# A block's products on TensorE: from eight interleaved stretches to two stretches of 128 samples

### Which function is being tuned?

```python
e = jnp.stack([tbl_0[ids[:, 0]], ..., tbl_25[ids[:, 25]]], axis=1)      # (2048, 26, 128)
combined = jnp.concatenate([e, r_dense_x[:, None, :]], axis=1)          # 27 rows each
z = jnp.einsum('bfd,bgd->bfg', combined, combined)[:, TRIU_I, TRIU_J]   # 351 pairs
h = jnp.concatenate([z, r_dense_x], axis=1)
h = jnp.maximum(h @ W_top1 + b_top1, 0.0)       # 479 -> 512
h = jnp.maximum(h @ W_top2 + b_top2, 0.0)       # 512 -> 256
y = h @ W_top3                                  # 256 -> 1
```

### What does the change do?

The products of a block run in two stretches, one for each half of its samples, with 64 samples into each `gram` bank. Layer 1 of the block before runs in whole units (one unit is 128 of the 512 outputs, 4 terms), layer 2 likewise, and they stand between the picks, the transposes of the second half and the two stretches. All four transposes of the second half are now placed behind the picks, and the first two picks of the next block stand around the second stretch. Three units of layer 1 share one PSUM bank, and one uses the bank of layer 2. In the last block the dense terms of its own layer 1 run ahead of layer 3 of the block before. The order of ScalarE's copies follows; the separate order for the last block is dropped.

```diff
@@ -113,7 +113,7 @@
         L1_UNITS, L2_UNITS = H1 // P, H2 // P
 
         def l1_out(b, o):
-            banks = [ring_m[1], ring_m[0], *(ring_t if last_block(b) else (ring_m[1], ring_m[0]))]
+            banks = [ring_m[1], ring_m[0], *ring_t] if last_block(b) else [ring_m[1], mlp, ring_m[1], ring_m[1]]
             return banks[o][:, 0:C]
 
         def l2_out(b, o):
@@ -179,7 +179,8 @@
         ZDMAS = [1, 1, 2]
         STEPS = NT
         Z_STEP = 6
-        TURNS = {1: (0, 0), 3: (0, 1), 5: (0, 2), 7: (0, 3), 8: (1, 0), 9: (1, 1)}
+        TURNS = {2: (0, 0), 4: (0, 1), 6: (0, 2), 8: (0, 3)}
+        TURNS_FIRST = {4: (0, 0), 6: (0, 1), 9: (0, 2), STEPS: (0, 3)}
 
         gathered = [[sem(f"gathered{t}_{u}") for u in range(TU)] for t in range(TL)]
 
@@ -368,28 +369,34 @@
 
         @block.tensor
         def _(pe):
-            def pick_rows(b, j):
-                if j == 0 and not early(b, 1):
-
-                    pe.wait_ge(picked_copied, b * PAIR)
-                if j % 2 == 0 and j >= 4:
-
-                    pe.wait_ge(picked_copied, b * PAIR + j // 2 - 1)
-                if early(b, 1):
-
-                    pe.wait_ge(hi_ready, UNITS_UPTO[j])
-                    pe.wait_ge(lo_ready, UNITS_UPTO[j])
+            def pick_chunks(b, j, first, n):
+                if first == 0:
+                    if j == 0 and not early(b, 1):
+
+                        pe.wait_ge(picked_copied, b * PAIR)
+                    if j % 2 == 0 and j >= 4:
+
+                        pe.wait_ge(picked_copied, b * PAIR + j // 2 - 1)
+                    if early(b, 1):
+
+                        pe.wait_ge(hi_ready, UNITS_UPTO[j])
+                        pe.wait_ge(lo_ready, UNITS_UPTO[j])
                 out = ring_m[(j // 2) % 2][:, (j % 2) * C:(j % 2 + 1) * C]
-                for i, (unit, c, n) in enumerate(TABLE_UNITS):
+                for i, (unit, c, m) in enumerate(TABLE_UNITS):
                     if unit != j:
                         continue
-                    pe.wait_ge(onehot_ready, b * NU + i + 1)
                     chosen = unit_slots(i)
-                    for k in range(c, c + n):
+                    for k in range(max(c, first), min(c + m, first + n)):
+                        if k == c:
+                            pe.wait_ge(onehot_ready, b * NU + i + 1)
                         nc.tensor.matmul(out, tab_hi[0:ROWS, FIRST[j] + k, :], chosen[:, k - c, :], start=(k == 0), stop=False)
                         last = nc.tensor.matmul(out, tab_lo[0:ROWS, FIRST[j] + k, :], chosen[:, k - c, :],
                                                 start=False, stop=(k == CHUNKS[j] - 1))
-                    last.then_inc(onehot_used, 1)
+                        if k == c + m - 1:
+                            last.then_inc(onehot_used, 1)
+
+            def pick_rows(b, j):
+                pick_chunks(b, j, 0, CHUNKS[j])
 
             def transpose_rows(b, t, u):
                 pe.wait_ge(gathered[t][u], (b + 1) * TSIZE[u] * 16)
@@ -402,25 +409,24 @@
                                                rows[:, t, f, :], ident[:, :])
                 last.then_inc(rows_transposed, 1)
 
-            def products(b, t, u, half):
-                if half == 0:
-                    pe.wait_ge(transposed_copied, transposed(b, t))
-                    if (t, u) == (0, 0):
-                        pe.wait_ge(picked_copied, (b + 1) * PAIR)
-                        pe.wait_ge(dense_copied, b + 1)
+            def products(b, t):
+                pe.wait_ge(transposed_copied, transposed(b, t))
+                if t == 0:
+                    pe.wait_ge(picked_copied, (b + 1) * PAIR)
+                    pe.wait_ge(dense_copied, b + 1)
+                for u in range(GU):
                     if t == 1:
 
                         pe.wait_ge(products_copied, g_use(b, 0, u) + 1)
                     elif not early(b, 1):
 
                         pe.wait_ge(products_copied, g_use(b - 1, 1, u) + 1)
-                for k in range(half * GS // 2, (half + 1) * GS // 2):
-                    for q in range(Q):
-                        s = q * G + GS * u + k
-                        one = et[:, t, s // 2, :, s % 2]
-                        last = nc.tensor.matmul(gram[u][32 * q:32 * q + F, k * F:(k + 1) * F],
-                                                one, one[:, 0:F], start=True, stop=True)
-                if half == 1:
+                    for k in range(GS):
+                        for q in range(Q):
+                            s = q * G + GS * u + k
+                            one = et[:, t, s // 2, :, s % 2]
+                            last = nc.tensor.matmul(gram[u][32 * q:32 * q + F, k * F:(k + 1) * F],
+                                                    one, one[:, 0:F], start=True, stop=True)
                     last.then_inc(products_ready, 1)
 
             def times(out, w_hi, w_lo, x_hi, x_lo, start, stop):
@@ -433,6 +439,9 @@
 
                 pe.wait_ge(lo_ready, NU + W_UNITS)
                 pe.wait_ge(bias_row_ready, 2)
+                wait_for_dense(b)
+
+            def wait_for_dense(b):
                 pe.wait_ge(dense_lo_ready, b + 1)
 
             def layer1(b, o, i):
@@ -442,12 +451,18 @@
                 if o == 0 and k < ZC:
                     pe.wait_ge(z_lo_ready[k], b + 1)
                 if i == 0 and not last_block(b):
-                    if o < 2:
-
-                        pe.wait_ge(picked_copied, (b + 1) * PAIR + PAIR - 1 + o)
-                    else:
-
-                        pe.wait_ge(h1_lo_ready, b * L1_UNITS + o - 1)
+                    if o == 0:
+
+                        pe.wait_ge(picked_copied, (b + 1) * PAIR + PAIR - 1)
+                    elif o == 1 and not early(b, 1):
+
+                        pe.wait_ge(y_ready, b)
+                    elif o == 2:
+
+                        pe.wait_ge(h1_lo_ready, b * L1_UNITS + 1)
+                    elif o == 3:
+
+                        pe.wait_ge(h1_lo_ready, b * L1_UNITS + 3)
                 x_hi, x_lo = (z_hi[0:n, k, :], z_lo[0:n, k, :]) if k < ZC else (dense_hi[:, :], dense_lo[:, :])
                 last = times(l1_out(b, o), w1_hi[0:n, k, cols], w1_lo[0:n, k, cols], x_hi, x_lo, i == 0, i == ZC)
                 if i == ZC:
@@ -459,9 +474,9 @@
                     if last_block(b):
 
                         pe.wait_ge(products_copied, NB * TL * GU)
-                    elif not early(b, 1):
-
-                        pe.wait_ge(y_ready, b)
+                    else:
+
+                        pe.wait_ge(h1_lo_ready, b * L1_UNITS + 2)
                 if o == 0:
                     pe.wait_ge(h1_lo_ready, b * L1_UNITS + i + 1)
                 cols = slice(o * P, (o + 1) * P)
@@ -470,15 +485,16 @@
                 if i == H1 // P - 1:
                     last.then_inc(l2_full, 1)
 
-            L1_TERMS, L2_TERMS = L1_UNITS * (ZC + 1), L2_UNITS * (H1 // P)
-
-            def mlp_terms(b, first, n):
-
-                for k in range(first, first + n):
-                    if k < L1_TERMS:
-                        layer1(b, k // (ZC + 1), k % (ZC + 1))
-                    else:
-                        layer2(b, (k - L1_TERMS) // (H1 // P), (k - L1_TERMS) % (H1 // P))
+            def layer1_units(b, first, end):
+
+                for o in range(first, end):
+                    for i in range(ZC + 1):
+                        layer1(b, o, i)
+
+            def layer2_unit(b, o):
+
+                for i in range(H1 // P):
+                    layer2(b, o, i)
 
             def layer3(b):
                 if last_block(b):
@@ -501,36 +517,50 @@
 
             def one_block(b):
                 behind = not early(b, 1)
-                share = 1 if last_block(b) else (L1_TERMS + L2_TERMS) // (2 * TL * GU)
-
-                for j in range(1, STEPS):
-                    if j in TURNS:
-                        transpose_rows(b, *TURNS[j])
-                    pick_rows(b, j)
+                turns = TURNS if behind else TURNS_FIRST
+
+                for j in range(2, STEPS + 1):
+                    if j in turns:
+                        transpose_rows(b, *turns[j])
+                    if j < STEPS:
+                        pick_rows(b, j)
                 if behind:
                     wait_for_layer1(b - 1)
-                for n in range(2 * TL * GU):
-                    if n in (2, 3):
-                        transpose_rows(b, 1, n)
-                    if behind:
-                        mlp_terms(b - 1, share * n, share)
-                    products(b, n // (2 * GU), n // 2 % GU, n % 2)
+                    layer1_units(b - 1, 0, 2)
+                transpose_rows(b, 1, 0)
+                if behind:
+                    layer1_units(b - 1, 2, 3)
+                transpose_rows(b, 1, 1)
+                products(b, 0)
+                if behind:
+                    layer1_units(b - 1, 3, 4)
+                transpose_rows(b, 1, 2)
+                if not last_block(b):
```

(79 more changed lines are left out.)

### What did one profiled run look like?

How to read it: one execution, slowest core, us unless ns; L and a number is a source line. 1 busy time by engine, 2 the same in 40 slices (tenths; PEclk the granted TensorE clock), 3 DMA queues, 4 the chain that set the end, 5 groups by cost and what they waited for, 6 DMA issues and landing times.

```text
span 369.3 us, 14367 instructions
## 1 busy us (share of the span) xinstructions
PE 329.5 (89%) x6258; PEld 311.0 (84%) x6258; DVE 235.5 (64%) x207; ACT 131.7 (36%) x286; POOL 251.9 (68%) x264
## 2 busy tenths in 40 slices
PE   0777476999999799999999999999999999998777
PEld 0666466998999698999989999999999999997766
DVE  4899546995469454796549763995479664960131
ACT  2365151342334223433334432343344333343212
POOL 6888777777777777777777777777777777770000
PEclk9999998999999899999999999999999999999989
DMA  6999723863446623565346733574457534611410
GB/s 177 268 272 258 170 84 101 174 151 82 104 100 162 114 69 89 140 135 111 84 109 163 124 78 85 142 147 101 92 127 143 108 87 104 167 55 27 66 41 0
DMA packets 53929, 44.42 MB, mean 120 GB/s; under 512 B 33235, under 2 KB 48080, under 8 KB 53906
## 3 DMA queue, kind: packets, MB, share of 16 engines
q1 hardware_dynamic: 44100, 26.98, 33.1%
q0 software_dynamic: 8192, 16.79, 18.2%
q10 hardware_dynamic: 1614, 0.31, 0.5%
HBM read 38.08 MB, written 5.98 MB: 119 GB/s over the span
## 4 chain that ended last, share of the span: by engine, by line
PE 72%; POOL 17%; issue 6%; DMA 4%; DVE 0%; ACT 0%; ACTq 0%; POOLq 0%
POOL rows L349 17%; PE ring_m L389 16%; PE ring_m L390 15%; PE gram L421 12%; PE ring_t L401 7%; PE ring_m L428 5%; PE ring_m L429 4%; PE ring_m L430 4%; DMA rows<-in_tbl,ids_all 3%; PE mlp L428 3%; PE mlp L429 2%; PE mlp L430 2%; DMA ids_all<-in_row_ids 0%; PE ring_t L428 0%; PE ring_t L429 0%
## 5 line engine op out<-in xcount | busy, mean ns | idle before, releaser
L349 POOL DMA_INDIRECT rows<-in_tbl,ids_all x256 | 251.0, 981 | 79.1 <-issue 74.4
L725 DVE TENSOR_TENSOR onehot<-idb,numbers 125x2048 fp32r<-125x2048 int32 (+1 forms) x88 | 184.7, 2134 | 33.0 <-PE ring_m L390 30.1
L389 PE MATMUL ring_m<-onehot,tab_hi 125*128 125x256 f32 x656 | 168.8, 295 | 15.3 <-DVE tab_lo L772 10.1
L390 PE MATMUL ring_m<-onehot,tab_lo 125*128 125x256 f32 x656 | 163.3, 287 | 0.0
L389 PEld LDWEIGHTS ring_m<-onehot,tab_hi 125*128 125x128 f32 x656 | 128.6, 196 | 16.7 <-issue 16.4
L390 PEld LDWEIGHTS ring_m<-onehot,tab_lo 125*128 125x128 f32 x656 | 128.7, 196 | 0.0
L555 ACT COPY et<-ring_t 128x512 f32<-128x512 f32 x64 | 42.2, 660 | 73.9 <-PE ring_t L401 73.7
L421 PE MATMUL gram<-et 128*27 128x27 f32 x4096 | 55.0, 195 | 7.9 <-issue 6.8
L421 PEld LDWEIGHTS gram<-et 128*27 128x27 f32 x4096 | 45.9, 107 | 18.7 <-issue 8.9
L401 PE MATMUL ring_t<-ident,rows 128*128 128x128 f32 x256 | 40.8, 282 | 10.8 <-DMA rows<-in_tbl,ids_all 10.0
L549 ACT COPY et<-ring_m 128x256 f32<-128x256 f32 x80 | 27.9, 410 | 51.7 <-PE ring_m L390 50.6
(11 more groups left out here) (70 smaller groups left out, 244.8 us busy)
## 6 DMA issues: line engine op xcount, KB each, us to landing
idb<-in_col_ids SPq DMA_DIRECT2D x80, 128.0 KB
scratch<-zc SPq DMA_DIRECT2D x28, 182.2 KB
stage<-in_tbl SPq DMA_DIRECT2D x10, 448.0 KB
rows<-in_tbl,ids_all POOLq DMA_INDIRECT x256
z<-scratch SPq DMA_DIRECT2D x16, 117.0 KB
dense_x<-in_r_dense_x SPq DMA_DIRECT2D x8, 128.0 KB
stage<-in_W_top SPq DMA_DIRECT2D x3, 256.0 KB
z<-scratch SPq DMA_DIRECT2D x7, 104.0 KB
```

Of the source, the lines that this page charges most:

```text
L349: pool.indirect_dma_start(out=rows[:, t, k, :], out_offset=None, in_=tables[f], in_offset=bass.IndirectOffsetOnAxis(ap=ids_all[:, b, t, k: ...
L389: nc.tensor.matmul(out, tab_hi[0:ROWS, FIRST[j] + k, :], chosen[:, k - c, :], start=(k == 0), stop=False)
L390: last = nc.tensor.matmul(out, tab_lo[0:ROWS, FIRST[j] + k, :], chosen[:, k - c, :], start=False, stop=(k == CHUNKS[j] - 1))
L725: nc.vector.tensor_tensor(unit_slots(i).rearrange("p n (s r) -> p n s r", r=WIDE), ids, row, ALU.is_equal).then_inc(onehot_ready, 1)
```

### What were the times without the change?

| part of the profile | value |
|---|---|
| time, median of 3 (lowest to highest) | 369.93 us (366.97 to 371.1) |
| the profiled execution: its own time, span | 371.08 us, 369.3 us |
| TensorE matmul busy, share of the span | 329.5 us, 89% |
| GpSimd | 251.9 us, 68% |
| VectorE | 235.5 us, 64% |
| ScalarE | 131.7 us, 36% |
| DMA, mean rate | 120 GB/s |
| chain that ended last | TensorE 72%, GpSimd 17%, issue 6%, DMA 4% |

### What was expected?

It took GpSimd's gathers, 40.0 us a block, to bound the loop, with the gain in the tail: 369.9 - 10 + 0.6, about 360.5 us, range 357 to 365.5.

### Faster or slower?

Slower: a run takes 3.2% more time than it did.

The changed kernel takes 381.25 us (378.98 to 382.15) where the kernel before takes 369.26 us in the same comparison: a ratio of 1.0319, 95% interval 1.0243 to 1.0394. The forecast was 360.5 us; the change makes the kernel slower by about 12 us. Of the runs further down, two had one execution more than 1.5% above their fastest: 383.69 us (third row of the table), which its ratio leaves out, and 377.45 us (last row), which its ratio holds.

What follows compares the result with a forecast made beforehand.

Steps and rivals of the forecast that it cites:

- Six switches saved are 1.2 us a block: TensorE, each block: six of eight switches into products go, at 0.2 us each, leaving some 38.9 us of work.
- The gathers' pace of 40.0 us is the floor of the loop, so TensorE catches up with it: Over the blocks: GpSimd's gathers still need 40.0 us a block, so TensorE, needing 38.9, only catches up with them.
- The last transposes start near 333.5, when the last gather lands: Block 7: last gather lands near 333, transposes start near 333.5 instead of 336.46, a gain of 3 us.
- 5.4 us from the transposes to the last copy, 3.6 for the store: Tail: layer-2 unit 1.4, products 2.7, transposes 0.6, copy 0.6; stores about 3.6 as before, then the z load.
- Ten us earlier: Tail: the z load starts near 342.5 instead of 352.52, taking 10 us off the time.
- 16.8, less under 1, plus 1 to 2: z load to end: 16.8 us before; dense terms ahead save under 1, colder clock and issue gaps return 1 to 2.
- The strongest way to the other side: TensorE waits for gathers or layer-1 remainder: 2 us in seven blocks, 14 lost against 10 gained, about 374 us; slower 0.03.

Runs made afterwards that it cites:

- third row of the table: Changed kernel with half of layer 1 after its products and block 6's layer 2 back behind the last block's second stretch: 377.68 us, ratio 1.0193 to the kernel before.
- last row: Changed kernel with both edits, the last block's order and z's remainders behind the last comparison: 373.39 us, ratio 1.0160 to the kernel before.

### Why was the prediction wrong?

The forecast was 360.5 us, and the kernel went from 369.26 to 381.25 us. The cause of the loss is the round trip of the products through the scratch: a block's products are copied, stored to DRAM, and loaded back as z. The change took away what lay under this round trip, in the loop and in the last block; two runs that each put one of these right took back 4.7 and 4.2 us.

- **The last block, about 4 of the 7.6 us that were lost behind block 7's picks.** The new order puts all of the previous block's layers 1 and 2 ahead of the last products. Before, 48 of their 72 matmuls ran behind the last products, while these went through the scratch. After, they stand ahead, and the last product copy ends 21.6 us behind the picks of block 7 instead of 14.3. From that copy to the start of the z load it takes 5.8 us, and TensorE, with only 14 matmuls left, idles for 7.37 us until z is there. With a unit of layer 1 and both of layer 2 put back behind the last products, the changed kernel's ratio to the one before fell from 1.0319 to 1.0193, and the tail from 45.15 to 41.31 us. With the loop's order put into the last block of the kernel before, that kernel rose from 370.32 to 373.95 us (a ratio of 1.0106, 1.0058 to 1.0155).
- **The loop, about 4 us.** Picking for the next block used to begin behind the products; now the first pick stands ahead of the second stretch, and two groups of transposes have left the picks, so 2.0 + 0.7 us less of TensorE's work cover the round trip; this is read from the order, and no run put that work back. z comes when VectorE is about to make the one-hots for the last picks, and VectorE took z's remainders (what the rounding of z leaves over, its low parts) first. The last picks of blocks 2 to 7 took 3.8 us more in all by waiting for that. With the remainders taken behind the comparison, the wait was gone, a block fell from 40.93 to 40.25 us (40.15 before the change), and the ratio fell from 1.0319 to 1.0206.

The two edits together took 373.39 us against 368.18 for the kernel before. What remains, 0.8% to 2.4%, was not isolated. There are two candidates. One is gaps in TensorE's last block that end with no release in the profile: 0.36, 1.48, 0.49 and 2.43 us up to the last products of the changed kernel, 4.8 us in all, against 2.5 us before. With both edits in they are 0.85, 0.63, 1.75 and 2.69 us, 5.9 in all, and there the last product copy still comes 18.8 us behind the picks, against 14.3 before. The other is the clock: in the changed kernel the granted clock fell to the lower of its two levels, 1.2 GHz, at 354.90 us, in the gap of 2.43 us, and rose only at 371.97 us; 24 matmuls behind the idle 7.37 us start 0.21 us apart instead of 0.12. With both edits in, the granted clock was back at 1.00 from 353.44 us on, ahead of the z load, so there the clock does not slow what follows on z; it stood at 0.50 from 346.61 us until then, under the layers behind the last products.

The steps of the forecast, one by one; the one that failed it is the start of the last transposes:

- *Six switches saved are 1.2 us a block.* The saving was there: the 72 matmuls of layers 1 and 2 fell from 9.98 to 8.99 us in a block, and layer 3 from 0.59 to 0.24. But the products rose from 6.3 to 7.8 us (7.55 to 8.15). A stretch of 64 records took 0.79 us on average; one of 256 took 3.9, not 3.2. So TensorE's block did not come down to the 38.9 us of the forecast: without the wait for z it was 40.25 us. The step costed a switch and held the rate inside a stretch constant, and it is not: the weight loads of one stretch in the loop ran 105 records before the first gap of 0.17 us and then stopped every 17 to 57:

```profile
217.64 1.07 PEld L428 LDWEIGHTS gram<-et 128*27 128x27 f32 x105 [0.17 <-issue]
218.88 0.31 PEld L428 LDWEIGHTS gram<-et 128*27 128x27 f32 x22 [0.17 <-issue]
219.37 0.62 PEld L428 LDWEIGHTS gram<-et 128*27 128x27 f32 x55 [0.18 <-issue]
220.15 0.28 PEld L428 LDWEIGHTS gram<-et 128*27 128x27 f32 x17 [0.16 <-issue]
220.62 0.61 PEld L428 LDWEIGHTS gram<-et 128*27 128x27 f32 x57 [0.20 <-issue]
```

- *The gathers' pace of 40.0 us is the floor of the loop, so TensorE catches up with it.* The gathers kept their pace: GpSimd's last one began at 331.65, a microsecond later than before. But TensorE was not down there: 40.93 us a block. Nor was a gather what it waited for: before the change the last transposes began 4.9 us behind the end of the last gather's instruction (336.46 against 331.60), after it 15.9 us.
- *The last transposes start near 333.5, when the last gather lands.* This step failed, by 15 us: they started at 348.44. Only the gather was considered as their release. In the new order four units of layer 1, the whole first stretch and a unit of layer 2 stand between the last picks and these transposes on TensorE itself; that part took 13.2 us from the end of the picks at 335.25, where it had been 4.7 us before.
- *5.4 us from the transposes to the last copy, 3.6 for the store.* It took 8.4 us to the end of the copy, of which 2.9 were the two issue gaps in the last products, and 5.8 us from there to the z load. The 3.6 us stand in no row of the kernel before: there the last packet of the store ended at 351.19, 5.1 us behind the copy. "Ten us earlier" became ten later. From the z load to the end it took 17.8 us; the forecast had 16.8, less under 1, plus 1 to 2, and that part was right.
- *The strongest way to the other side.* The forecast named a loss of 2 us a block by waiting for gathers or for layer 1 behind a comparison. A comparison was in it, but the wait was for z, at about 0.6 us a block, and the tail (the time behind block 7's picks), which it counted as a gain of 10 us, was a loss of 7.6.

### What carries over to other kernels?

When work is moved ahead of the last producer of a store-and-load round trip, ask what is left to run under the round trip: here TensorE did about the same work, and the order of it cost some 4 us at the end and 4 us in the loop. Follow the trip round the whole block to its last consumer before moving anything; it can end in an engine's queue in front of work that has nothing to do with it, as z's remainders did in front of the one-hots, and there the cure is the order of that queue. A limit by another engine, such as the gathers here, dates an instruction only if everything ahead of it on its own engine is counted too.

### What did the runs show of the hardware?

A dense run of small matmuls slows as it gets longer: within the loop, a stretch of 64 records took 0.79 us on average, one of 128 took 1.6 to 2.0 us where the changed kernel had four stretches a block, and one of 256 took 3.7 to 4.1 us. In the last block, which is not in a loop, 128 records took 1.30 us behind one gap, but gaps of up to 2.43 us stood in the stretches; the profile names nothing that ended them. The Trainium skill, "Runtime: NRT & Kernel Launch", section "Instruction fetch mechanics", says that instructions are fetched in blocks of 16 KiB and that this is mostly hidden. The size agrees with the profile's instruction queue (18 packets, 0.29 MB, 16 KB each).

The traces tie the gaps of the last block to that queue. In the changed kernel its packets ended at 340.76, 344.64, 350.62 and 354.37 us, and the four gaps at 342.24, 345.97, 351.84 and 355.57, each 1.2 to 1.5 us behind a packet. Over all seven kernels 23 of the 24 such gaps over 0.3 us in the last block ended 1.2 to 1.5 us behind one. With the loop's order in the last block of the kernel before, four packets came between 334.5 and 347.2 us and no such gap. So these gaps look like waits for instructions, which then were not hidden here; no run changed the fetching, so the cause is not shown. The slower pace in the loop is another thing: in the changed kernel the queue moved no 16 KB packet between 111.4 and 326.1 us, and what slows a long stretch there stays open.
